# A decoder layer on one core: a new order of the steps on all five engines

**Trace summary.** How to read it: one execution, slowest core, us unless ns; L and a number is a source line. 1 busy time by engine, 2 the same in 40 slices (tenths; PEclk the granted TensorE clock), 3 DMA queues, 4 the chain that set the end, 5 groups by cost and what they waited for, 6 DMA issues and landing times. The chain is left out here.

```text
span 721.5 us, 15836 instructions
## 1 busy us (share of the span) xinstructions
PE 654.3 (91%) x5488; PEld 447.3 (62%) x5488; DVE 547.3 (76%) x1160; ACT 428.9 (59%) x849; POOL 331.3 (46%) x306
## 2 busy tenths in 40 slices
PE   5788899999999999999999999999999999977683
PEld 4354566676767576676767675767766666634341
DVE  2463886979798888989797988889888978674623
ACT  2326476757667485757577675857576757644140
POOL 3207481817373553728082735537282818362001
PEclk9698999999999999999999999999999999997675
DMA  4323233332413233242424132322423231303000
GB/s 138 97 66 99 78 91 90 89 90 52 135 51 94 74 91 86 75 119 75 119 56 137 46 104 68 91 81 80 115 75 105 75 104 31 104 2 103 16 1 29
DMA packets 64511, 58.31 MB, mean 81 GB/s; under 512 B 9136, under 2 KB 64176, under 8 KB 64432
## 3 DMA queue, kind: packets, MB, share of 16 engines
q1 hardware_dynamic: 64432, 57.31, 28.2%
HBM read 14.81 MB, written 4.19 MB: 26 GB/s over the span
## 5 line engine op out<-in xcount | busy, mean ns | idle before, releaser
L854 DVE TENSOR_REDUCE peakX<-work 128x2 f32<-128x512 f32 x256 | 158.7, 681 | 6.3 <-PE work L446 5.0
L719 ACT ACTIVATE ptX<-score 128x512 f32<-128x512 f32 x256 | 135.7, 608 | 33.7 <-PE score L488 32.7
L842 DVE TENSOR_REDUCE peakS<-work 128x2 f32<-128x512 f32 (+3 forms) x176 | 105.6, 635 | 25.7 <-PE work L432 25.6
L711 ACT ACTIVATE ptS<-score 128x512 f32<-128x512 f32 x192 | 105.0, 619 | 7.0 <-PE score L471 6.9
L1077 POOL TENSOR_SCALAR_AFFINE_SELECT ptS<-ptS 128x512 f32<-128x512 f32 (+1 forms) x96 | 87.1, 920 | 35.3 <-ACT ptS L711 34.1
L446 PE MATMUL work<-kaX,qaX 96*128 96x256 bf16 x512 | 89.5, 278 | 9.1 <-DVE peakX L854 4.2
L488 PE MATMUL score<-qaX,kaX 98*128 98x256 bf16 x512 | 86.0, 283 | 7.4 <-DMA qaX<-negX 6.5
L1099 POOL COPY vaX<-kvraw 128x256 f32<-128x256 f32 x32 | 12.9, 431 | 172.8 <-PE out_bank L528 172.8
L1091 POOL TENSOR_TENSOR q_rsq<-q_msq,halfpow 128x32 f32<-128x32 f32 x16 | 87.0, 5436 | 2.6 <-POOL q_msq L1086 0.4
L1091 POOL TENSOR_TENSOR k_rsq<-k_msq,halfpow 128x32 f32<-128x32 f32 x16 | 86.9, 5433 | 2.3
L446 PEld LDWEIGHTS work<-kaX,qaX 96*128 96x128 bf16 x512 | 43.7, 99 | 56.9 <-DVE peakX L854 21.1
(11 more groups left out here) (115 smaller groups left out, 1218.6 us busy)
## 6 DMA issues: line engine op xcount, KB each, us to landing
qaS<-partS SPq DMA_DIRECT2D x96, 128.0 KB, 2.4
kaX<-k_parts SPq DMA_DIRECT2D x96, 128.0 KB, 2.4
qaX<-q_parts SPq DMA_DIRECT2D x96, 128.0 KB, 2.4
xT<-in_xT SPq DMA_DIRECT2D x16, 256.0 KB, 3.1
ctxT<-in_ctxT SPq DMA_DIRECT2D x16, 256.0 KB, 3.1
x_res<-in_x SPq DMA_DIRECT2D x16, 256.0 KB, 3.1
out<-x SPq DMA_DIRECT2D x16, 256.0 KB, 2.2
wkvx<-in_wkv SPq DMA_DIRECT2D x1, 512.0 KB, 5.6
```

The costliest lines, as they stand in the source:

```text
L711: act.activation(dst, score_of(b, "S", c)[:, :], ACT.Exp, scale=SCALE)\
L719: act.activation(ptX[:, kt, h:h + 2, :].rearrange("p h q -> p (h q)"), score_of(b, "X", c)[:, :], ACT.Exp, scale=SCALE).then_inc(signal["e ...
L842: dve.tensor_reduce(peak["S"][:, 0:HC * BLOCKS].rearrange("p (x i) -> p i x", i=BLOCKS)[:, i, x:x + n], w[:, 0:n * keys].rearrange("p (j k ...
L854: dve.tensor_reduce(top[:, t, h:h + 2], w[:, :].rearrange("p (h k) -> p h k", h=2), AX.X, ALU.max).then_inc(w.drained, 1)
```

**Timings so far.**

| | before |
|---|---|
| median of 3 runs | 726.37 us (725.48 to 727.67) |
| the profiled execution: time, span | 723.18 us, 721.5 us |
| TensorE matmuls, busy | 654.3 us (91%) |
| VectorE busy | 547.3 us (76%) |
| ScalarE busy | 428.9 us (59%) |
| GpSimd busy | 331.3 us (46%) |
| mean granted TensorE clock, share of full | 0.954 |

**Computes.**

```python
x = _layernorm(x + attn(x, w_attn, w_proj))             # causal, one K and V for 16 heads
x = _layernorm(x + xattn(x, ctx, Wq, Wkv, Wproj, q_gamma, k_gamma))
# xattn: q = rmsnorm(x @ Wq), k = rmsnorm(ctx @ Wk), softmax(q k / 4) v @ Wproj
x = _layernorm(x + clip((x @ sign(weights).T) * scale + bias, -100, 100))
```

**Change tried.** All five orders are replaced; the functions that emit the steps stay as they are. The new orders are made so that VectorE's instructions that touch SBUF alone never run beside GpSimd's selects (`mask`) and copies (`vX`). A turn now begins with `kv:0` on TensorE, where it began with `maxS:0`. Among the moves within a turn are those of `kX` (from between `kvS` and `vT` to after `maxS:8`), `t2S` (from after `qkX:7` to after `qkX:8`, with `t1S` earlier), `kN` on VectorE (from ahead of `mX` to behind `maxS:3`) and `rsK` on GpSimd (from between the masks to behind them).

```diff
--- before.py
+++ after.py
@@ -45,32 +45,32 @@
 
 ORDER = {
     "SP": """
-kXstack:0@5 kXstack:1@5 qXstack:0@5 kXstack:2@5 qXstack:1@5 weights:1@3 qXstack:2@5 mS@3 qSstack:0@2 qSstack:1@2
-qSstack:2@2 weights:0@2 mX@5 loadR@3 loadC@3 store@7 loadX
+loadC@3 mX@5 weights:0@3 loadR@3 loadX weights:1@3 kXstack:0@4 kXstack:1@4 qXstack:0@4 kXstack:2@4 qXstack:1@4
+qXstack:2@4 mS@2 store@7 qSstack:0@1 qSstack:1@1 qSstack:2@1
 """,
     "PE": """
-maxS:0@2 maxS:1@2 maxS:2@2 qkX:0@5 qkX:1@5 qkX:2@5 maxS:3@2 t1S:0@3 qkX:3@5 maxS:4@2 qkX:4@5 t1S:1@3 qkX:5@5 qkX:6@5
-maxS:5@2 qkX:7@5 t2S@3 qkX:8@5 maxS:6@2 maxS:7@2 qkX:9@5 maxS:8@2 qkX:10@5 qkX:11@5 pvX:0@5 qkX:12@5 x2T@6 maxS:9@2
-qkX:13@5 qkX:14@5 qkX:15@5 maxS:10@2 qX@4 t3S@3 ffn@6 qS mS@2 pvX:1@5 kv:0@3 t1X:0@5 t1X:1@5 kv:1@3 maxX:0@4 qkS:0@2
-maxX:1@4 qkS:1@2 qkS:2@2 maxX:2@4 t2X@5 maxX:3@4 maxX:4@4 qkS:3@2 qkS:4@2 maxX:5@4 maxX:6@4 qkS:5@2 maxX:7@4 qkS:6@2
-t3X@5 qkS:7@2 qkS:8@2 maxX:8@4 maxX:9@4 maxX:10@4 qkS:9@2 qkS:10@2 maxX:11@4 qkS:11@2 maxX:12@4 pvS:0@2 x1T@3
-maxX:13@4 maxX:14@4 maxX:15@4 q@3 mX@4 kvS kX@3 vT@1 pvS:1@2
+kv:0@4 maxX:0@5 maxX:1@5 qkS:0@3 t2X@6 maxX:2@5 qkS:1@3 maxX:3@5 maxX:4@5 qkS:2@3 maxX:5@5 qkS:3@3 qkS:4@3 maxX:6@5
+t3X@6 qkS:5@3 maxX:7@5 qkS:6@3 maxX:8@5 qkS:7@3 maxX:9@5 qkS:8@3 maxX:10@5 maxX:11@5 qkS:9@3 qkS:10@3 maxX:12@5
+qkS:11@3 kv:1@4 maxX:13@5 x1T@4 maxX:14@5 maxX:15@5 pvS:0@3 mX@5 q@4 pvS:1@3 vT@2 maxS:0@2 qkX:0@5 qkX:1@5 t1S:0@3
+qkX:2@5 t1S:1@3 qkX:3@5 maxS:1@2 qkX:4@5 qkX:5@5 maxS:2@2 kvS@1 qkX:6@5 maxS:3@2 qkX:7@5 maxS:4@2 qkX:8@5 t2S@3
+qkX:9@5 maxS:5@2 qkX:10@5 maxS:6@2 qkX:11@5 maxS:7@2 maxS:8@2 kX@4 qkX:12@5 maxS:9@2 qkX:13@5 maxS:10@2 qkX:14@5
+qkX:15@5 pvX:0@5 qX@4 t3S@3 mS@2 x2T@6 pvX:1@5 ffn@6 qS t1X:0@5 t1X:1@5
 """,
     "ACT": """
-kX@4 kvT@1 otS:1@3 vS@2 expX:0@5 expX:1@5 expX:2@5 expX:3@5 expX:4@5 expX:5@5 expX:6@5 expX:7@5 expX:8@5 expX:9@5
-expX:10@5 kHigh@1 expX:11@5 t2S@3 expX:12@5 x2T@6 otX:0@5 kXMid@4 qX@4 expX:13@5 expX:14@5 expX:15@5 qXMid@4 mS@2
-otX:1@5 qS kv:0@3 kv:1@3 expS:0@2 expS:1@2 expS:2@2 t2X@5 expS:3@2 expS:4@2 expS:5@2 kSq@3 expS:6@2 expS:7@2 expS:8@2
-x1T@3 expS:9@2 kMid@1 expS:10@2 expS:11@2 otS:0@2 mX@4 q@3 qMid qSq@3
+expX:9@5 expX:10@5 expX:11@5 expX:12@5 kX@4 expX:13@5 kXMid@4 expX:14@5 qX@4 expX:15@5 otX:0@5 kHigh@1 mS@2 qXMid@4
+x2T@6 otX:1@5 qS kv:0@3 expS:0@2 t2X@5 expS:1@2 expS:2@2 expS:3@2 expS:4@2 expS:5@2 expS:6@2 expS:7@2 expS:8@2
+expS:9@2 qMid kMid@1 expS:10@2 kv:1@3 expS:11@2 x1T@3 kSq@3 mX@4 otS:0@2 q@3 qSq@3 otS:1@2 expX:0@4 vS@1 expX:1@4
+expX:2@4 expX:3@4 expX:4@4 expX:5@4 kvT expX:6@4 expX:7@4 expX:8@4 t2S@2
 """,
     "DVE": """
-ln3@7 qN@4 maxS:7@2 maxS:8@2 maxS:9@2 kXLow@4 maxS:10@2 setGamma@3 qXRest@4 sum1@3 fBias@6 qXLow@4 fClip@6 qLow@1
-fSum@6 mS@2 stats1@3 qRest kRest@1 t1X:0@5 aggr1@3 setFfn@2 t1X:1@5 stats3@6 aggr3@6 maxX:0@4 maxX:1@4 maxX:2@4
-maxX:3@4 maxX:4@4 maxX:5@4 maxX:6@4 kSum@3 maxX:7@4 sum2@5 maxX:8@4 ln1@3 maxX:9@4 maxX:10@4 maxX:11@4 maxX:12@4
-maxX:13@4 maxX:14@4 maxX:15@4 kN@3 mX@4 stats2@5 kLow@1 qSum@3 kXRest@3 maxS:0@1 maxS:1@1 maxS:2@1 maxS:3@1 t1S:0@2
-aggr2@5 maxS:4@1 t1S:1@2 maxS:5@1 maxS:6@1 ln2@5
+maxX:10@5 maxX:11@5 ln1@4 maxX:12@5 maxX:13@5 maxX:14@5 maxX:15@5 kSum@4 mX@5 kLow@2 stats2@6 qSum@4 maxS:0@2 aggr2@6
+t1S:0@3 setFfn@5 t1S:1@3 maxS:1@2 maxS:2@2 maxS:3@2 kN@4 maxS:4@2 maxS:5@2 maxS:6@2 maxS:7@2 setGamma@4 maxS:8@2
+fClip@7 maxS:9@2 kXRest@4 qN@4 maxS:10@2 fSum@7 ln2@6 stats3@7 aggr3@7 qXRest@4 kXLow@4 mS@2 kRest@1 ln3@7 qXLow@4
+sum1@3 stats1@3 aggr1@3 qLow@1 fBias@6 t1X:0@5 qRest t1X:1@5 maxX:0@4 maxX:1@4 maxX:2@4 maxX:3@4 maxX:4@4 maxX:5@4
+maxX:6@4 sum2@5 maxX:7@4 maxX:8@4 maxX:9@4
 """,
     "POOL": """
-rstd1@1 mask:0 mask:1 mask:2 rsK@1 mask:3 mask:4 mask:5 rsQ@1 rstd2@3 vX:0@1 vX:1@1 rstd3@3
+rstd3@5 rstd1@1 vX:0@2 vX:1@2 mask:0 mask:1 mask:2 mask:3 mask:4 mask:5 rsK@1 rsQ@1 rstd2@3
 """,
 }
 
```

**Effect.** Change in run time: -2.9%.

The new order takes 704.08 us (703.05 to 704.81, 4 runs) where the old one took 725.92 us beside it (724.13 to 727.67, 4 runs): a ratio of 0.9705, 95% interval 0.968 to 0.9731, or 21.8 us less. It is faster, by more than was forecast. The profiled execution took 704.78 us, with a span of 703.1 us; TensorE is busy 645.2 us of it (92%), VectorE 539.3, ScalarE 435.8, GpSimd 336.6, and the mean granted clock is 0.962.

What follows compares the result with a forecast made beforehand. TensorE, busy 97.52 of 100 us mid-span, was taken as the bound; 726.4 - 7.7 - 3 + 3 = 718.7 us, plus 1.3 us for new small waits, gave 720 us, 8 times in 10 between 709 and 732 us.

Steps and rivals of the forecast that it cites:

- What can be won there is TensorE's idle time, some 13 us: Mid-span, TensorE's work is a floor as no instruction goes; only its idle time, some 13 us from 100 to 600 us, is winnable.
- The wait ahead of t2S goes: 7.7 us: TensorE's idle time before the transposes of onS, 0.48 us an item, vanishes with more matmul steps between: 7.7 us over 16.
- The wait of maxX on the reductions may stay: TensorE's wait at maxX for VectorE's reductions, 3.2 us, may remain; no gain was counted for it.
- The wait of pvS for the masks shrinks: 3 us: TensorE's 2.8 us wait at pvS shrinks, as k's power no longer sits between the masks: 3 us over all items.
- The cover between mX and the first cross score shrinks: 3 us lost: Cover before the first cross score shortens about 0.2 us an item; that wait, 0.8 us so far, grows some 3 us.
- The contention is real but lies off that path: Moving k's product off the selects gives VectorE some 8 us over 16 items; little reaches the end, VectorE having slack.

**Why the prediction was wrong.**

The new order is faster mainly because TensorE meets fewer results that VectorE has not finished; that VectorE and GpSimd no longer collide does not give the gain by itself. It takes 704.08 us against 725.92 (ratio 0.9705, 0.968 to 0.9731); the forecast was 720 us, with 709 to 732 as its range. The direction held and the size did not. With GpSimd's selects cut short in the old order, so that VectorE's product for k lost its delay, the time was 723.85 us against 724.84; with the collision still avoided but one product on TensorE put back beside its first half, as the old order has it, the new order took 725.91 us. Below, a period is the time from one transpose of the cross-attention's maxima (`mX`, one for each item) to the next, and the ten middle ones have the clock at full speed in both kernels. Each step of the forecast is named in bold and then judged.

- **What can be won there is TensorE's idle time, some 13 us: the step that failed.** The gain is 21.8 us. First, the idle time was no ceiling. In the ten middle periods idle time fell from 9.2 us to 3.9 and busy time by 4.1 us more, with the same matmuls at the same clock (395.5 us with 386.34 busy became 386.1 with 382.24). Matmuls overlap, so a wait shorter than the tail of the matmul before it shows as busy: in the old order a step began 0.31 us after the last one, where 0.22 is the undelayed distance, with no idle time booked. Taken from the starts in the ten periods, such delays come to an estimated 8.3 us in the old order and 2.9 in the new. The Trainium skill warns of the measure, in "Perfetto Trace Analysis", section "Identifying the Most-Contended Engine": matmul busy share is no good measure of how near TensorE is to its limit. The trace agrees, by those 4.1 us. Second, the sum left out the ends: the first period gave 2.0 us, filling 1.3, and the four periods in which the pipeline empties 5.4. There the granted clock rose too (0.89 to 0.93 in the filling, 0.95 to 0.97 in the emptying), and what it gave is not separated.
- **The wait ahead of t2S goes: 7.7 us.** The wait of these transposes (of the self-attention's output, which VectorE writes) went, from 6.2 us to 0.0 between 100 and 600 us, but it was not worth its length by itself. With `t2S` alone moved in the old order the time fell by 3.4 us (ratio 0.993, 0.9908 to 0.9952). Of the wait, 2.5 us came back as idle time at later steps and some within the busy time; the ten middle periods of the profiled execution were only 1.0 us shorter, and its tail ran at a higher clock (0.75 and not 0.62).
- **The wait of maxX on the reductions may stay: put at nothing, and wrong.** `maxX` are the score products out of which VectorE reduces the row maxima. Their wait fell from 3.2 to 0.3 us and was a main part of the gain. Among the reductions VectorE also summed k's squares, and its work set the pace. With that sum cut by 0.5 us an item in the old order, and no step moved, the time fell by 3.7 us (ratio 0.9923, 0.9894 to 0.9953) and the wait to 0.8 us. The cut also ended the delay of k's product by the selects (680 ns); but with the selects cut short instead, that delay went too, the wait stayed at 3.1 us and the ten periods gained 0.2 us, so it is the sum that counts here. With the shorter sum and the later `t2S` it fell by 8.6 us (0.9847, 0.9813 to 0.988); with the last layer norm also moved behind the reductions, 714.04 against 727.03 us (0.9824, 0.9787 to 0.9862). In the ten middle periods these three gain 7.6 us of the new order's 9.4; in all runs with the shorter sum the product for k has lost its delay as well.
- **The wait of pvS for the masks shrinks: 3 us.** The wait of the product with the values went from 2.8 us to 0.0 as forecast, but it is not shown to be worth 3 us: with the selects cut short in the old order it went to 0.0 as well, together with VectorE's delay, and the time fell by 1.0 us (0.2 in the ten middle periods).
- **The cover between mX and the first cross score shrinks: 3 us lost.** The mechanism was right and the size low: the wait of the cross scores for the rows of maxima grew from 0.8 to 5.3 us in some 13 items, about 5.5 us over 16.
- **The contention is real but lies off that path: right for the old order.** The product for k took a median of 1161 ns beside the selects and 681 away from them. With the selects cut short in the old order it fell to 682 ns, and the time to 723.85 us from 724.84 (ratio 0.9979, 0.9957 to 1.0002). The Trainium skill, in "SBUF — State Buffer", section "SBUF: two separate sides", describes a port pair that VectorE and GpSimd lock in turn, VectorE among others for an instruction with two inputs in SBUF. The 1161 ns agree. In the old order two statistics instructions, with one input each, took 0.73 us beside a select, and as much in the new order away from them.

**How tight the new order is** shows in one undo: with `kv:1` alone, the second half of the product that gives the cross-attention's k and v, put back beside `kv:0` on TensorE and ScalarE, it took 725.91 us, all of the gain gone, with TensorE waiting 16.3 us from 100 to 600 us for the first layer norm. The 1.94 us of `kv:1` are what TensorE does meanwhile. This does not mean that `kv:1` is worth 21 us in the old order, where the layer norm and the transposes stood elsewhere.

**What stays open.** Some 9 of the 21.8 us are in none of the runs on the old order: the best of them reached 1.76% of the 2.95%. By the stretches, the largest part of what is missing lies where the pipeline empties (5.4 us in the new order, 1.6 in the old one with the three changes). Which of the moved steps gives it was not tried. What the contention would cost inside the new order, or in any kernel with TensorE's other waits gone, was not isolated either: in every run with the shorter sum VectorE's product had lost its delay too, and the one that also cut the selects was bound by SyncE's queue.

**What to carry to other kernels.**

In a software pipeline in which one engine is "busy" 97%, do not take its idle time for all that can be won: compare the distance of starts with the undelayed one, and the length of a whole period. A single wait taken away may come back at the next tight place, so look for the engine that is late at several of them (here VectorE, draining PSUM), and put work that needs nothing from it into the gaps. When a step moves on one engine, move what waits for it on the in-order DMA queue as well.

**What the runs showed of the hardware.**

- One late store on SyncE held all copies behind it: moving one layer norm by some microseconds on VectorE cost 32 us against the kernel without that move, and nothing when the store stood behind the copies.
- A pair of 96x256 matmuls is drawn 0.38 us long and followed by the next step after 0.22 us; one that started 0.31 us after the step before it showed no idle time.
- Where VectorE's product met the selects, either could be the one to wait: in the old order the product took a median of 1161 ns and the selects of 512 elements 701 in the mean; with the sum of k's squares cut, 680 and 801.
- Cutting a select from 512 or 1024 elements a partition to 64 took VectorE's product from 1161 to 682 ns, and moved the time of the kernel by 0.2%.
